# The slot numbers that destinations are compared with, read from PSUM in place of SBUF (a graph network layer, first pass)

### What does this kernel compute?

```python
h = jnp.maximum(_layernorm(x, axis=-1), 0.0)          # nodes, 12500 x 128
# with h as x, src as row, dst as col, batch all zero:
h = jnp.concatenate([x[row], bcol[row], edge_attr], axis=1)
h = jax.nn.relu(_bn(h @ W1 + b1, g1, be1))            # 212500 x 256
ssum = jax.ops.segment_sum(h, col, num_segments=x.shape[0])
cnt = jax.ops.segment_sum(jnp.ones((h.shape[0],), h.dtype), col, num_segments=x.shape[0])
agg = ssum / jnp.maximum(cnt, 1.0)[:, None]
h2 = jnp.concatenate([x, bcol, agg], axis=1)
h2 = jax.nn.relu(_bn(h2 @ W2 + b2, g2, be2))
return jax.nn.relu(h2 @ W3 + b3)                      # the caller adds x to it
```

### What was edited?

The 32 slot numbers are copied once, before the destinations are converted, into 32 columns of bank 5 of PSUM that nothing else uses; the same bank holds the counts. The comparison reads its second operand from there and no longer from the SBUF tile `iota`. The first operand (`dst_f`) and the result (`near`) stay in SBUF, and all other uses of `iota` stay as they are.

```diff
         ps_near = psum[:, 5, 2 * P:2 * P + COUNT_SETS]
+        ps_iota = psum[:, 5, 3 * P:3 * P + SPAN]
...
             def split_destinations():

+                dve.tensor_copy(ps_iota, iota[:, 0:SPAN])
                 dve.wait_ge(s_ei, 48)
...
                     dve.tensor_tensor(near[:, 0:n, :], dst_f[:, a:a + n].unsqueeze(2).to_broadcast([P, n, SPAN]),
-                                            iota[:, 0:SPAN].unsqueeze(1).to_broadcast([P, n, SPAN]), ALU.is_equal)
+                                            ps_iota.unsqueeze(1).to_broadcast([P, n, SPAN]), ALU.is_equal)
```

### What did one profiled run look like?

The page is one execution under the profiler, slowest core; times in us unless marked ns, Lnnn a source line. Parts: engine busy times, 40 slices in busy tenths (PEclk is TensorE's granted clock), DMA queues, the critical chain, the costliest instruction groups (busy, mean ns, idle before and its releaser), DMA issues. The chain is left out here.

```text
span 2850.1 us, 39413 instructions
## 1 busy us (share of the span) xinstructions
PE 2268.9 (80%) x12138; PEld 882.3 (31%) x12138; DVE 1396.5 (49%) x2302; ACT 972.9 (34%) x1601; POOL 1760.7 (62%) x1838
## 2 busy tenths in 40 slices
PE   4687778758777777777777787777779999999989
PEld 4322212212222222222222222222134334444449
DVE  6422222343333333333433333333248998898868
ACT  4422222222222222222222222222235556556546
POOL 7777777777777777777777777777732222222210
PEclk9988888879988899889998888898879999999999
DMA  9677777768777777777777777777749999999956
GB/s 282 212 252 241 246 238 252 258 217 285 239 250 242 245 246 244 239 246 243 256 241 245 244 247 236 250 246 247 232 158 345 350 349 340 342 348 343 341 195 170
DMA packets 273158, 741.18 MB, mean 260 GB/s; under 512 B 47735, under 2 KB 101541, under 8 KB 272944
## 3 DMA queue, kind: packets, MB, share of 16 engines
q1 hardware_dynamic: 192224, 526.86, 52.0%
q0 software_dynamic: 77856, 210.89, 25.2%
q10 hardware_dynamic: 2864, 0.86, 0.2%
HBM read 501.63 MB, written 236.81 MB: 259 GB/s over the span
## 5 line engine op out<-in xcount | busy, mean ns | idle before, releaser
L643 POOL DMA_INDIRECT sums<-P_d,late x1569 | 1506.9, 960 | 479.5 <-issue 466.8
L1379 PE MATMUL psum<-late,sums 128*128 128x512 f32 x1660 | 934.8, 688 | 263.7 <-DVE sums L1080 253.6
L1080 DVE TENSOR_TENSOR sums<-psum,sums 128x1024 f32<-128x1024 f32 x392 | 478.9, 1222 | 1307.7 <-DMA sums<-P_d,late 1283.5
L731 ACT ACTIVATE sums<-sums 128x1024 f32<-128x1024 f32 x416 | 438.8, 1055 | 1510.2 <-DVE sums L1080 1470.0
L1379 PEld LDWEIGHTS psum<-late,sums 128*128 128x128 f32 x1660 | 313.8, 210 | 882.1 <-DVE sums L1080 451.4
L1123 DVE TENSOR_TENSOR late<-late,psum 128x1024 f32<-128x1024 f32 (+1 forms) x407 | 482.2, 1211 | 36.5 <-DMA late<-m_d 34.5
L1322 PE MATMUL psum<-sums,ones 128*32 128x512 f32 x830 | 489.2, 674 | 7.6 <-ACT sums L731 7.6
L1323 PE MATMUL psum<-sums,ones 128*32 128x512 f32 x830 | 489.2, 674 | 0.0
L1324 PE MATMUL psum<-sums,ones 128*32 128x512 f32 x830 | 489.1, 674 | 0.0
L1325 PE MATMUL psum<-sums,ones 128*32 128x512 f32 x830 | 489.1, 674 | 0.0
L672 POOL TENSOR_TENSOR late<-dst_f,iota 128x384 f32<-128x384 f32 (+1 forms) x139 | 115.3, 831 | 379.0 <-PE psum L1491 374.8
(11 more groups left out here) (216 smaller groups left out, 1991.4 us busy)
## 6 DMA issues: line engine op xcount, KB each, us to landing
m_d<-sums SPq DMA_DIRECT2D x415, 512.0 KB
late<-m_d SPq DMA_DIRECT2D x406, 512.0 KB, 5.5
sums<-in_ea_main SPq DMA_DIRECT2D x103, 512.0 KB, 4.4
sums<-P_d,late POOLq DMA_INDIRECT x1569
sums<-P_d SPq DMA_DIRECT2D x1536, 1.0 KB
P_d<-sums SPq DMA_DIRECT2D x24, 512.0 KB, 3.1
nodes<-in_x SPq DMA_DIRECT2D x24, 256.0 KB, 6.5
late<-in_x SPq DMA_DIRECT2D x24, 256.0 KB, 3.2
```

The lines of the kernel that those rows point to most:

```text
L643: pool.indirect_dma_start(out=m_s[s][0:r, k * L:(k + 1) * L], out_offset=None, in_=P1_d, in_offset=bass.IndirectOffsetOnAxis(ap=idx[0:r, G ...
L731: act.activation(q_s[g % Q_SLOTS][0:r, 0:w], m_s[g % M_SLOTS][0:r, 0:w], ACT.Square).then_inc(s_q, 1)
L1080: dve.tensor_tensor(m_s[s][0:r, 0:w], ps_m[place_m[g]][0:r, 0:w], m_s[s][0:r, 0:w], ALU.add).then_inc(s_m, 1)
L1379: ins = pe.matmul(ps_m[place_m[g]][:, 2 * i * L:2 * (i + 1) * L], ea[:, i * P:(i + 1) * P], W1c[:, :], start=True, stop=g not in xg_no, sk ...
```

### How fast was the old version?

| | |
|---|---|
| median of 3 runs | 2847.34 us (2839.38 to 2848.46) |
| span of the profiled execution, from the first to the last instruction | 2850.1 us |
| mean granted TensorE clock in it | 0.907 of full speed |
| busy share of the span | TensorE 80%, VectorE 49%, ScalarE 34%, GpSimd 62% |
| busy from 1000 to 1600 us (600 us, first pass) | TensorE 456.98, VectorE 220.51, ScalarE 147.08, GpSimd 455.70 us |
| DMA share from 1000 to 1600 us | 0.75, 245 GB/s |

### What was expected?

GpSimd's row of gathers was taken to bound the first pass. Of 17.0 us of gather stretching, 2 us were left to short instructions, giving 2847.3 - 15 = 2832 us, between 2823 and 2843 us.

### What happened to the run time?

Faster: a run takes 0.51% less time than it did.

| | before | after |
|---|---|---|
| median of 6 runs | 2843.80 us (2837.99 to 2849.69) | 2829.78 us (2825.87 to 2831.39) |
| ratio after / before | | 0.9949, 95% interval 0.9935 to 0.9964 |
| profiled execution: its own time, span | none noted, 2850.1 us | 2828.99 us, 2827.3 us |
| the 1569 gathers, busy | 1506.9 us | 1485.5 us |
| start of the last gather | 2095.3 us | 2073.2 us |

The kernel became 14.0 us faster. In the two traces the span fell by 22.8 us, and 22.1 us of it was won by the time the last gather started, so the second pass plays no part. The traced execution of before, with its span of 2850.1 us, was slower than the slowest of the six timed ones (2849.69 us), so the two traces differ by more than the medians do.

The account below looks back on a forecast made before the run.

Parts of the forecast that it names:

- That the row of gathers bounds the first pass: First pass: GpSimd's 1569 gathers, 960 ns each with 0.30 us of issue between, set its length; VectorE and TensorE have slack.
- That the comparison stretches a gather because two operands are in SBUF: Counting steps: a gather starting 0.18 us into the 0.95 us comparison takes 1.59 us instead of 0.95 us, read as contention.
- The size: Gathers during counting steps: 16.5 ns extra each, times 1031, is 17.0 us, or 0.24 us for each of 70 comparisons.
- 17.0 us of stretched gathers: Counting steps: gathers average 0.9651 us against 0.9487 us before those steps; the 16.5 ns difference times 1031 gathers.
- 2 us that the short instructions around the comparison would keep: Part of the 17.0 us left to the short tensor-scalar instructions around the comparison, which the change keeps.
- The forecast's 0.9487 us for an undisturbed gather: Mean gather before the counting steps, 340.57 us over 359 gathers, the base for the 16.5 ns difference.
- That nearly all of it would reach the end: Gathers run back to back to the pass's end, so nearly all the saving shows: 2847.3 - 15 = 2832 us.
- That the operand in PSUM would add no time: Comparison on VectorE keeps its 0.95 us; the one copy of 32 columns costs some tenths of a microsecond, off the path.
- The forecast's way to a slower kernel: Repeated PSUM row doubles the comparison: 66 us more VectorE time, a third showing, about 2869 us; chance of slower 0.04.

### Why was the prediction right?

The main cause: the comparison, by reading both operands from SBUF, held up the starts of the gathers that bound the first pass; with one operand in PSUM it doesn't. A gather that starts 0.18 us into the comparison took 1.59 us before and takes 0.95 us after, while the comparison itself stayed at 0.95 us. With the slot numbers copied to another SBUF tile instead of PSUM, the kernel took 2845.5 us, as before (2844.4 us), and all gathers together 1501.6 us; with them in PSUM it took 2829.8 us, and the gathers 1485.5 us.

- *That the row of gathers bounds the first pass* held. The gathers run with the same 0.30 us between them in both kernels, and the last one starts 22.1 us earlier in a span that is 22.8 us shorter.
- *That the comparison stretches a gather because two operands are in SBUF* held. An added comparison of that kind, whose result nobody reads, brought the time back to 2846.5 us; an added reduction that reads as many values from one SBUF operand in 0.94 us left it at 2830.5 us. What the two instructions share in the hardware, and which part of the gather's work waits at its start, no run shows.
- *The size*, 17.0 us of stretched gathers less 2 us that the short instructions around the comparison would keep, came out at 14.0 us for the 15 forecast. By the interval of the ratio the gain lies between 10 and 18 us, so that it is only 1 us off is in part luck. The 17.0 us held: read one by one in the trace of before, the 55 gathers that start inside a comparison and the 49 under way when one begins took 16.9 us more than as many others of the same stretch, at 0.9488 us each. The forecast's 0.9487 us for an undisturbed gather was a mean that counts cut gathers whole, and it came out right by accident; the gathers that start in its stretch average 0.9499 us, which would have given 15.8 us. The 2 us were too much: with the comparison left out as well, the gathers of the changed kernel were shorter by only 0.6 us over the counting steps.
- *That nearly all of it would reach the end* held. With the copy in the other SBUF tile the gathers took 16.1 us more than with it in PSUM, and the median was 15.7 us higher. The trace of before shows more, 21.4 us of gather time, since there every gather was some 3 ns longer (median 949 ns against 946 ns in every other run), ahead of the first comparison and behind the last one too, which makes some 4 us over 1569 of them. That is not the contention: the kernel with the other SBUF tile has as many gathers that start inside a comparison (55) and 946 ns. What made that one execution slower is not shown.
- *That the operand in PSUM would add no time* held: 946 ns in the median, against 950 ns, and the one copy into PSUM took 0.18 us. The forecast's way to a slower kernel, a comparison twice as long, did not come.

### What carries over to other kernels?

When GpSimd's gathers pace a stage, compare one gather that starts during a VectorE instruction with one that starts elsewhere, before asking what the VectorE instruction itself costs; here 66 us of VectorE work were free (with 65 us of it left out the time was 2826.6 against 2829.8 us) and their hold-up cost some 15 us. If the long gathers begin inside an instruction with two SBUF operands, try to read one of them, the small constant one, from PSUM; here this took the mean gather of the counting steps from 0.9651 to 0.9455 us. An instruction with one SBUF operand is not safe by that alone: a reduction of 768 values in 0.94 us left the gathers alone (0.9456 us), a tensor-scalar instruction that did as many in 0.57 us did not (0.9511 us).

### What did the runs show that was not expected?

A tensor-scalar instruction with a single SBUF operand held gathers up as well: added once to each counting step of the changed kernel it lasted 0.57 us and cost 7 us (2836.8 against 2829.8 us). Almost half of what the gathers lost there, 2.6 of 5.7 us, was lost by gathers that had begun before it, which the comparison hardly touched (0.2 us in the trace of before); which part of a gather waits then is not shown. Nor is it shown what in the instruction does it: beside the reduction that cost nothing it differs in its pace (0.57 against 0.94 us for as many values), its operation and its result (768 bf16 against 24 f32).

The comparison itself was hardly ever held up: the longest one before the change took 968 ns, 18 ns over its median, also with a gather under way when it began (0.95 us at 1201.23 us). But after the change the short tensor-scalar instructions behind the comparison, at most 344 ns before, sometimes take longer themselves (lines of the timelines, kernel after):

```profile
867.69 0.34 DVE L1040 TENSOR_SCALAR late<-iota,late 128x128 f32<-128x128 f32 x1
...
867.94 0.51 DVE L1040 TENSOR_SCALAR late<-iota,late 128x128 f32<-128x128 f32 x1
...
867.46 0.95 POOL L644 DMA_INDIRECT sums<-P_d,late  x1 [0.30 <-issue]
```

The second begins 0.48 us into a gather and takes 0.51 us; 27 of the 139 take over 350 ns, and the mean rose from 339 to 360 ns, 2.9 us over all. That time lies on VectorE, which is busy for 49% of the span, so by the author's estimate it costs nothing here; no run shows it apart.
